# Normalised rows and a product of Wq and Wk ahead of the scores, in a perceiver block

## The edit

The layer-normalised rows are now formed on VectorE and turned on TensorE, in place of a turned copy of x from memory. Each row of the turned Wq gets its mean taken off and bq added, the turned rows get 1/256 added (a normalised row has the sum zero, so that this product is x_hat Wq + bq), and Wq and Wk are multiplied with each other before the rows come in. The attention weights of the FFN are read ahead of Wk, on the same queue. The products of the attention bias stand between the products of the prelude. Low parts of turned chunks 2 and 4 go from GpSimd to VectorE, and the low parts of the rows of chunk 6 go to GpSimd, those of chunk 5 to VectorE. The orders of all engines are changed in many places, also in the cross-attention steps, the self-attention and the FFN, and the bias before the last GELU of tile 0 is added by VectorE in place of a product of a row of ones. The diff, cut to its core:

```diff
-        TURNED_LOW_POOL, ROWS_LOW_POOL = (2, 4, 5, 6, 7), (1, 2, 7, 5)
-        TURNED_LOW_DVE, ROWS_LOW_DVE = (1, 3), (3, 4, 6)
+        TURNED_LOW_POOL, ROWS_LOW_POOL = (5, 6, 7), (1, 2, 6, 7)
+        TURNED_LOW_DVE, ROWS_LOW_DVE = (1, 2, 3, 4), (3, 4, 5)
...
             load_x_rows()
-            load_x_turned()
-            load_bq()
+            load_vectors()
+            load_weight(attnw_sb, 5, D, ld_attnw)
+            load_wk()
             load_turned(0)
             load_turned(1)
             load_turned(2)
             load_ctx(0)
             load_turned(3)
...
-            load_vectors()
-            load_weight(attnw_sb, 5, D, ld_attnw)
             load_ctx(1)
...
             def x_rstd():
-                pool.wait_ge(stats_ready, 1)
+                pool.wait_ge(stats_ready, 2 * TT + 1)
                 nc.gpsimd.tensor_tensor(rstd[:], var_eps[:], neg_half[:, 0:TT], ALU.pow).then_inc(rstd_ready, 1)
...
             x_rstd()
-            low_turned(2)
             low_rows(1)
             low_rows(2)
-            low_turned(4)
             low_turned(5)
             low_turned(6)
             low_turned(7)
+            low_rows(6)
             low_rows(7)
-            clear_v()
-            low_rows(5)
+            ln_power(0)
             k_power(0)
             q_power(0)
-            ln_power(0)
+            clear_v()
             ln_power(1)
...
-            def project_x(e):
-                pe.wait_ge(ld_wq, 16)
-                pe.wait_ge(ld_xT, 16)
+            def turn_x(t):
+                pe.wait_ge(consts, 5)
+                pe.wait_ge(x_hat_ready, t + 1)
                 for c in range(DC):
-                    mm(qx_bank[e][:, 0:TOK], wq_sb[:, c, e * P:(e + 1) * P], xT[:, c], start=(c == 0), stop=False)
-
-            def minus_sums():
-                pe.wait_ge(warm_ready, 2)
-                pe.wait_ge(ld_wq, 16)
+                    last = transpose(x_bank[t][:, c * P:(c + 1) * P], x_hat[:, t, c * P:(c + 1) * P])
+                last.then_inc(x_turned, 1)
+
+            def fold_weights(part):
+                pe.wait_ge(ld_wk, 16)
+                if part == 0:
+                    pe.wait_ge(wq_shifted_act, 1)
+                else:
+                    pe.wait_ge(wq_shifted_dve, 1)
+                for c, e in (((0, 0), (1, 0)), ((0, 1),), ((1, 1),))[part]:
+                    last = mm(fold_bank[c][:, 0:DX], wq_sb[:, e, c * P:(c + 1) * P], wkT[:, e], start=(e == 0),
+                              stop=(e == DC - 1), skip_group_check=True)
+                if part:
+                    last.then_inc(fold_done, 1)
+
+            def fold_x(c):
+                pe.wait_ge(folded[c], 1)
+                for t in range(TT):
+                    pe.wait_ge(xT_ready[t], 1)
+                for d in range(DC):
+                    last = mm(g_bank[d][:, 0:TOK], fold_sb[:, c, d * P:(d + 1) * P], xT[:, c], start=(c == 0),
+                              stop=(c == DC - 1))
+                    if c == DC - 1:
+                        last.then_inc(g_done, 1)
+
+            def bias_scores():
                 for c in range(DC):
-                    last = mm(sums_bank[0:1, 0:D], minus_col[:], wq_sb[:, c], start=(c == 0), stop=(c == DC - 1))
-                last.then_inc(sums_done, 1)
-
-            def turn_stats():
-                pe.wait_ge(stats_ready, 3)
-                pe.wait_ge(consts, 5)
+                    pe.wait_ge(folded[c], 1)
                 for t in range(TT):
-                    last = mm(tok_bank[0:2, t * P:(t + 1) * P], mean_std[:, t], ident[:], start=True, stop=True)
-                last.then_inc(tok_done, 1)
-
-            def centre_q(e):
-                pe.wait_ge(sums_ready, 1)
-                pe.wait_ge(ld_bq, 16)
-                pe.wait_ge(tok_ready, 1)
-                mm(qx_bank[e][:, 0:TOK], row_pair[0:2, e * P:(e + 1) * P], tok_pair[0:2, :], start=False,
-                   stop=True).then_inc(qx_done, 1)
-
-            def fold_k(d):
-                pe.wait_ge(ld_wk, 16)
-                for e in range(DC):
-                    pe.wait_ge(qx_ready[e], 1)
-                    last = mm(g_bank[d][:, 0:TOK], wkT[:, e, d * P:(d + 1) * P], qx[:, e], start=(e == 0),
-                              stop=(e == DC - 1))
-                last.then_inc(g_done, 1)
-
-            def bias_scores():
-                pe.wait_ge(ld_wk, 16)
-                pe.wait_ge(tok_ready, 1)
-                for t in range(TT):
-                    for e in range(DC):
-                        pe.wait_ge(qx_ready[e], 1)
-                        last = mm(prep_bank[:, t:t + 1], qx[:, e, t * P:(t + 1) * P], wkT[:, e, D:DX], start=(e == 0),
-                                  stop=(e == DC - 1))
+                    pe.wait_ge(xT_ready[t], 1)
+                    for c in range(DC):
+                        last = mm(prep_bank[:, t:t + 1], xT[:, c, t * P:(t + 1) * P], fold_sb[:, c, D:DX], start=(c == 0),
+                                  stop=(c == DC - 1))
                 last.then_inc(qbk_done, 1)
-
-            def turn_rstds():
-                pe.wait_ge(stats_ready, 4)
-                pe.wait_ge(consts, 5)
-                for t in range(TT):
-                    last = mm(turn_bank[0:1, t * P:(t + 1) * P], score_scale[:, t:t + 1], ident[:], start=True, stop=True)
-                last.then_inc(rstd_row_done, 1)
-
-            def spread_rstds():
-                pe.wait_ge(rstd_row_ready, 1)
-                mm(spread_bank[:, 0:TOK], ones_row[0:1, :], rstd_row[0:1, :], start=True, stop=True).then_inc(rstd_all_done, 1)
...
-                    for b in range(JB // 2):
-                        whole_scores(b)
+                    whole_scores(0)
...
-            def whole_scores(b):
-                for c in range(DC):
-                    pe.wait_ge(g32_ready, c + 1)
-                    last = mm(S_bank[0][:, b], t0[:, c, b * P:(b + 1) * P], g32[:, c], start=(c == 0), stop=(c == DC - 1))
+            def whole_scores(c):
+                pe.wait_ge(g32_ready, c + 1)
+                for b in range(JB):
+                    last = mm(S_bank[0][:, b], t0[:, c, b * P:(b + 1) * P], g32[:, c], start=(b % 2 == 0 and c == 0),
+                              stop=(c == DC - 1), skip_group_check=True)
                 return last
...
-                    for b in range(JB // 2, JB):
-                        last = whole_scores(b)
-                    last.then_inc(s_done, 1)
+                    whole_scores(1).then_inc(s_done, 1)
...
-            minus_sums()
-            project_x(0)
-            turn_stats()
-            turn_rstds()
-            project_x(1)
-            centre_q(0)
-            centre_q(1)
-            spread_rstds()
-            fold_k(0)
-            fold_k(1)
+            fold_weights(0)
+            fold_weights(1)
+            turn_x(0)
+            turn_x(1)
+            fold_weights(2)
+            attn_bias()
+            fold_x(0)
+            fold_x(1)
             bias_scores()
             scores_high(0)
             scores_low(0)
...
             turn_max(0)
-            attn_bias()
             scores_low(4)
...
             weigh(0, 0)
             weigh(0, 2)
-            scores_high(7)
             weigh(1, 0)
-            scores_low(7)
             weigh(1, 1)
             weigh(1, 2)
             weigh(2, 0)
+            scores_high(7)
             weigh(2, 1)
+            scores_low(7)
             weigh(2, 2)
             weigh(3, 0)
             weigh(3, 1)
+            weigh(3, 2)
             turn_max(1)
-            weigh(3, 2)
             weigh(4, 0)
...
             weigh(12, 0)
             weigh(12, 1)
-            turn_an(0)
             weigh(12, 2)
             weigh(13, 0)
-            xattn_out(0)
             weigh(13, 1)
             weigh(13, 2)
+            turn_an(0)
             weigh(14, 0)
+            weigh(14, 1)
+            xattn_out(0)
+            weigh(14, 2)
+            weigh(15, 0)
             turn_x1(0)
-            weigh(14, 1)
-            weigh(14, 2)
-            project_k(0)
-            project_q(0)
-            weigh(15, 0)
             weigh(15, 1)
             weigh(15, 2)
+            project_k(0)
+            turn_an(1)
+            project_q(0)
+            xattn_out(1)
             project_v(0)
-            turn_an(1)
+            turn_rstd(0)
+            turn_x1(1)
             turn_k(0)
-            turn_rstd(0)
             turn_q(0)
-            xattn_out(1)
+            project_k(1)
             self_scores(0, 0)
...
             first(0, 0, 0)
+            first(0, 0, 1)
             turn_x2(1)
-            first(0, 0, 1)
+            first(0, 1, 0)
+            first(0, 1, 1)
+            turn_h(0, 0)
             x_attn(1)
-            first(0, 1, 0)
-            turn_h(0, 0)
+            turn_h(0, 1)
+            second(0, 0, 0)
+            second(0, 0, 1)
+            second(0, 1, 0)
             turn_xa(1)
-            first(0, 1, 1)
+            second(0, 1, 1)
```

(252 more changed lines are left out.)

89 lines of the change are left out of this document (29 added, 60 removed).

## The computation

```python
def xattn(q_in, k_v, Wq, bq, Wk, bk, Wv, bv):
    q = q_in @ Wq + bq
    k = k_v @ Wk + bk
    v = k_v @ Wv + bv
    sim = einsum('bid,bjd->bij', q, k) * 256 ** -0.5
    return softmax(sim) @ v

x = x + xattn(layernorm(x), ctx, ...)      # x is 256 x 256, ctx is 4096 x 256
x = x + self_attention(layernorm(x), ...)  # 16 heads, groups of 64 rows, RMS norm of q and k
x = x + ffn(x, ...)                        # attn_w after a LayerNorm, 8 experts of width 1024, next_w
```

## Baseline

| | before |
|---|---|
| median of 3 runs | 117.33 us (116.93 to 118.01) |
| the profiled execution, its time and its span | 117.27 us, span 115.5 us |
| TensorE products, busy | 109.0 us (94%) |
| TensorE weight loads, busy | 85.1 us (74%) |
| VectorE, busy | 75.9 us (66%) |
| ScalarE, busy | 58.9 us (51%) |
| GpSimd, busy | 31.3 us (27%) |
| chain that ended last | TensorE 74%, VectorE 15%, ScalarE 5%, issue 4% |
| HBM read, mean rate | 29.50 MB, 258 GB/s |

### Its profile

The page is one execution under the profiler, slowest core; times in us unless marked ns, Lnnn a source line. Parts: engine busy times, 40 slices in busy tenths (PEclk is TensorE's granted clock), DMA queues, the critical chain, the costliest instruction groups (busy, mean ns, idle before and its releaser), DMA issues.

```text
span 115.5 us, 2468 instructions
## 1 busy us (share of the span) xinstructions
PE 109.0 (94%) x926; PEld 85.1 (74%) x926; DVE 75.9 (66%) x194; ACT 58.9 (51%) x102; POOL 31.3 (27%) x34
## 2 busy tenths in 40 slices
PE   5999999999999999979999999989988999999990
PEld 2346989999999799959999988778776253276450
DVE  3441783658999999999979958876876443401231
ACT  4118566779559995757984564266165110050010
POOL 6120745889501839900000041120020200000000
PEclk9999999999999999999999999999999999999998
DMA  1999999938957089660799999999999900000002
GB/s 35 393 410 402 352 334 382 391 126 304 380 181 273 7 258 383 176 275 6 221 380 423 420 422 416 431 420 426 413 416 416 373 21 0 0 0 6 0 11 80
DMA packets 8734, 29.90 MB, mean 259 GB/s; under 512 B 914, under 2 KB 2580, under 8 KB 7700
## 3 DMA queue, kind: packets, MB, share of 16 engines
q1 hardware_dynamic: 8436, 29.24, 66.1%
q10 hardware_dynamic: 288, 0.53, 1.2%
HBM read 29.50 MB, written 0.26 MB: 258 GB/s over the span
## 4 chain that ended last, share of the span: by engine, by line
PE 74%; DVE 15%; ACT 5%; issue 4%; DVEq 0%; ACTq 0%
PE psum L692 13%; PE psum L541 7%; PE psum L854 6%; PE psum L875 6%; PE psum L619 4%; PE psum L545 4%; PE psum L623 4%; PE psum L641 3%; PE psum L629 3%; DVE wide_a L1531 3%; DVE head_max L1527 2%; PE psum L812 2%; PE psum L896 2%; PE psum L837 2%; PE psum L554 2%
## 5 line engine op out<-in xcount | busy, mean ns | idle before, releaser
L483 POOL TENSOR_TENSOR t_hl<-raw_turned,t_hl 128x1024 fp32r<-128x1024 f32 x5 | 12.6, 2533 | 12.9 <-ACT t_hl L1057 12.9
L501 POOL TENSOR_TENSOR root<-base,neg_half 128x1 f32<-128x1 f32 (+1 forms) x8 | 4.6, 585 | 38.5 <-DVE base L1488 21.8
L619 PE MATMUL psum<-gH,t_hl 128*128 128x256 f32 x56 | 11.6, 289 | 0.2 <-issue 0.2
L623 PE MATMUL psum<-gL,t_hl 128*128 128x256 f32 x56 | 11.3, 283 | 0.0
L1369 DVE TENSOR_TENSOR block_max<-psum,block_max 128x512 f32<-128x512 f32 x12 | 8.3, 690 | 3.1 <-ACT sc_first L1092 2.4
L692 PE MATMUL psum<-c_last,pH 128*128 128x258 f32 (+1 forms) x64 | 9.7, 289 | 0.0
L619 PEld LDWEIGHTS psum<-gH,t_hl 128*128 128x128 f32 x56 | 8.8, 191 | 0.7 <-issue 0.6
L623 PEld LDWEIGHTS psum<-gL,t_hl 128*128 128x128 f32 x56 | 8.7, 192 | 0.0
L692 PEld LDWEIGHTS psum<-c_last,pH 128*128 128x128 f32 x64 | 8.5, 189 | 0.1
L641 PE MATMUL psum<-gH,t_hl 128*128 128x256 f32 x56 | 8.1, 287 | 0.0
L854 PE MATMUL psum<-w_slots,xaT 128*32 128x512 f32 x64 | 7.9, 598 | 0.0
(11 more groups left out here) (189 smaller groups left out, 242.5 us busy)
## 6 DMA issues: line engine op xcount, KB each, us to landing
w_slots<-in_L_ffn_w SPq DMA_DIRECT2D x16, 1024.0 KB, 9.9
raw_turned<-in_ctx_turned SPq DMA_DIRECT2D x7, 512.0 KB, 6.9
raw_ctx<-in_ctx_rows SPq DMA_DIRECT2D x7, 512.0 KB, 6.1
w_slots<-in_b_rows SPq DMA_DIRECT2D x2, 512.0 KB, 14.7
wqkv_sb<-in_weights SPq DMA_DIRECT2D x1, 768.0 KB, 5.7
t<-in_ctx_turned SPq DMA_DIRECT2D x1, 512.0 KB, 6.1
c<-in_ctx_rows SPq DMA_DIRECT2D x1, 512.0 KB, 8.7
wkT<-in_wk_turned ACTq DMA_DIRECT2D x1, 257.0 KB, 4.6
```

What stands on the lines that cost most here:

```text
L483: nc.gpsimd.tensor_tensor(tL[:, k % T_RING], rawT[:, k % RAW_RING], tH[:, k % T_RING].bitcast(F32), ALU.subtract).then_inc(turned_low_pool, 1)
L619: mm(S_bank[k % 2][:, b], tH[:, k % T_RING, c, b * P:(b + 1) * P], gH[:, c], start=(b % 2 == 0 and c == 0), stop=False, skip_group_check=True)
L623: mm(S_bank[k % 2][:, b], tH[:, k % T_RING, c, b * P:(b + 1) * P], gL[:, c], start=False, stop=False, skip_group_check=True)
```

## Timing with the edit

Change in run time: -2.8%.

The changed kernel took 114.21 us (median of 4 runs) against 117.35 us for the kernel before in the same session: a ratio of 0.9719, with a 95% interval of 0.9671 to 0.9766, so 2.8% faster. The execution profiled there took 119.35 us, 4.5% over the median, and the ratio leaves it out as a slow one. So most lines of the profile after are from a second session of the same kernel, whose profiled execution took 114.98 us with a span of 113.3 us. That session gave 114.63 us against 116.99, a ratio of 0.9784 (0.9737 to 0.9830). The experiments ran in that second session and in a third, in which the kernel before took 117.62 us and the changed kernel was not run.

What follows compares the result with a forecast made beforehand. TensorE was taken to bound the first 14 us and stay busy behind them: scores 1.5 us earlier plus 0.84 us of moved bias products, 2.3 to 2.4 us, less 0.3 for VectorE, gave 115.3 us, range 114.0 to 117.1.

Steps and rivals of the forecast that it cites:

- The main cause: Prelude: a shorter TensorE list ahead of the first scores, which would begin near 12.8 us, 1.5 us earlier.
- The length of the new list: Prelude on TensorE: 6.06 us of products by rows of the same shapes, plus 0.4 us of waiting for copies.
- Wk as the start of the list: Prelude: TensorE's list can start only once Wk, now fourth among the loads, is there; taken as 6.3 us.
- The 0.84 us for moving the attention-bias products: Behind the first scores: these products leave their old place at 29 us, counted as 0.84 us gained.
- The 0.3 us taken off for VectorE: Middle stretch: VectorE, busy 40.8 of 44 us, takes two more low parts of 1.21 us; 0.3 us lost.
- its case for a slower kernel: Low parts delay maxima and exponentials, and the first tile's output product starts later: 118.4 us; slower by over 1%, chance 0.12.
- The end: End of the kernel: nothing for the reordering; second bias product off the last chain, but finish(0) ahead of the last products.

## Review

### Why the prediction was right in its direction, and where its sum was off

The forecast was 115.3 us, 2.0 us faster; measured were 114.21 us, 3.1 us faster, which is inside its range of 114.0 to 117.1, near the lower end. The main cause of the gain is a shorter list of TensorE products before the first scores: 8.31 us before, 5.89 us after.

**The main cause was forecast rightly.** The 2.42 us that the list lost are more than any other term. With four products that nothing reads, 1.73 us, put into that list, it grew by 1.73 us, the stretch from the first scores to the last sum stayed at 97.54 us, and the kernel took 116.05 us. With the new prelude and all orders behind it as in the kernel before, it took 115.10 us, against 116.99 for the kernel before and 114.63 for the whole change in the same session.

**The length of the new list was over-estimated by 0.57 us.** The prediction had 6.06 us of products and 0.4 us of waiting for copies, 6.46 us; it took 5.89. The four turns of the normalised rows took 0.44 us, not 0.59, and no gap was left, because the attention-bias products filled it: with these 0.83 us taken out of the list it became only 0.53 us shorter.

**Wk as the start of the list was right as a mechanism in most of the traces, and its time varied.** The prediction had the list start when Wk lands, at 6.3 us. Wk was there at 7.16 us in the trace of the changed kernel, at 7.78 with the FFN's old order, and soon enough for a start at 6.18 with the new prelude and the old orders behind it, all three with the same order of loads. The runs of the first session, with spans of 112.2 to 112.5 us, had no trace that I could read the start from; with the 100.2 us from first scores to the end of the span (113.3 less 13.09) they would have had their scores at 12.0 to 12.3 us, and so a list starting at 6.1 to 6.4 (an estimate). Near that time a second condition takes over, which the prediction had only as a wait between products: ScalarE's centring of Wq. With Wk read ahead of the attention weights the centring ended at 6.19 us and the list started at 6.30, though Wk was there before.

**The 0.84 us for moving the attention-bias products was wrong: this step failed.** The prediction counted them in full as time gained behind the scores, where they had stood at the first maxima. Put back to that place in the changed kernel (113.96 us), they cost 0.25 us there, since a wait of TensorE for VectorE shrank from 0.67 us to none, and save 0.53 us in the prelude: the move itself loses 0.28 us. With the later orders of the kernel before, their move gained nothing: from the first scores to the second turn of the maxima it took 35.94 us with them and 35.94 us without them, as TensorE waited 0.43 us for the first maxima where it had not waited, and 0.44 us in place of 0.20 at the scores of chunk 7. (Between the first scores and the last sum these two traces differ by 0.22 us, 98.49 and 98.27, which comes later, in the self-attention.) Here, products taken out of TensorE's list ahead of a wait for VectorE were mostly given back as a longer wait.

**The 0.3 us taken off for VectorE had the wrong sign.** The prediction feared that VectorE, with two more low parts, would pace the middle. TensorE does wait for VectorE with the new prelude and the old orders (the 0.43 us), but there the low parts of chunks 2 and 4 are still on GpSimd, so they are not the reason. The new orders, with these low parts on VectorE, take that wait and the one of 0.44 us away: 97.54 against 98.27 us from scores to last sum, 0.73 us faster. The prediction gave these orders nothing. Which of the many moves does it was not taken apart. That the first row tile's output product starts later, which the prediction had in its case for a slower kernel, cost nothing that can be seen: the whole stretch from scores to the FFN is 0.65 us shorter than with the old orders.

**The end came out as forecast, but by two effects that cancel:** nothing was forecast, 0.09 us was measured between the FFN's first product and the last sum. The prediction had the second bias product off the last chain. It is still on it (0.62 us at 107.47 us); the product saved is that of tile 0, 0.62 us, and TensorE idles 0.57 us before its last product instead.

Together, for an ordinary start of Wk: 2.4 us from the list and 0.95 us from behind the scores, less 0.2 us for the later start, is 3.2 us; the first session measured 3.1. The forecast of 2.0 us was short by the 0.57 us of the list and by 0.4 us behind the scores, where it had 0.84 less 0.3, and 0.95 was measured. That this second miss is not larger is luck: 0.84 us was counted for a move that gave little or nothing there, and nothing for orders that gave 0.73.

### What to carry to other kernels

When one engine runs a fixed list without gaps before the main stage, its length can be worth its full price (here 1.73 us more in the list took nothing off the 97.54 us behind it), and the sum by rows of the same shape came out within 0.6 us. A product moved out of a later stage is worth only what the next wait in that stage does not give back: look for the next idle bracket behind its old place before counting it. And where a list starts with a load, the landing of that load moves the time: here it came 3.8 to 7.0 us after its issue in executions that issued the same loads in the same order.

### What the runs showed of the hardware

**A VectorE operation on one column lasted until a GpSimd operation ended.** At the second maxima, the update of the running maximum (`top`, 128 x 1) runs once per row tile. In the changed kernel, by the timeline (GpSimd and VectorE; the VectorE row sums both operations):

```profile
44.44 2.20 POOL L470 TENSOR_TENSOR c_last<-raw_ctx,c_last 128x1024 fp32r<-128x1024 f32 x1
...
45.26 1.65 DVE L1357 SCALAR_TENSOR_TENSOR top<-own_max,qbk_sb,top 128x1 f32<-128x1 f32 x2
...
47.85 0.48 PE L631 MATMUL psum<-diagonal,ones_sq 128*128 128x256 f32 x1 [0.67 <-DVE diagonal L1374]
```

The shortest, median and longest of the two, in ns, in the changed kernel:

```profile
L1357 DVE SCALAR_TENSOR_TENSOR top<-own_max,qbk_sb,top x2: 222/808/1394, 45.3 to 46.7; 128x1 f32<-128x1 f32 x2
```

One took 222 ns, the other 1394, from 45.26 to 46.65; GpSimd's low part ended at 46.64. With the attention-bias products put back at the first maxima:

```profile
41.34 4.57 POOL L470 TENSOR_TENSOR c_last<-raw_ctx,c_last 128x1024 fp32r<-128x1024 f32 x2 [2.67 <-ACT c_last L1025]
...
45.19 1.00 DVE L1357 SCALAR_TENSOR_TENSOR top<-own_max,qbk_sb,top 128x1 f32<-128x1 f32 x2
```

Here GpSimd ended at 45.91 us and the held operation (743 ns) at 45.93, and TensorE did not wait for the diagonals at all. That is 0.65 us of hold less and 0.67 us of TensorE's wait less. Counted from the first scores, VectorE reached this update 0.90 us later than in the changed kernel (33.07 against 32.17 us) and was through with it only 0.25 us later (34.07 against 33.82). So the 0.83 us of bias products cost 0.25. In the kernel before, too, the two ends fall together (48.85 and 48.86 us, a hold of 1434 ns). At the first maxima the form that has own_max as its only tensor input beside a scalar per row (TENSOR_SCALAR, 128 x 1) took 215 ns while a GpSimd operation of 2.41 us ran beside it. The ends agree within 0.02 us in all eight traces, but no run took the GpSimd operation away, so the hold is read and not tested. By the Trainium skill, SBUF — State Buffer, "Who interferes with whom", a VectorE instruction with two inputs in SBUF contends with a GpSimd instruction that reads SBUF, and the port pair that they share is an exclusive lock. The later form reads the two tensors own_max and top, and these traces agree, with 1394 and 743 ns where the free ones took 222 and 220.

**In one execution a late load cost twice, through the clock.** In the profiled execution of the first session Wk landed only at 9.18 us, and TensorE idled for 3.9 us. The windows of that trace (stretch, length, then busy us of TensorE's products and weight loads, VectorE, ScalarE and GpSimd, the granted clock, and the loads):

```profile
5.30:9.20 3.90, 0.02 (x1) 0.00 (x0) 2.87 (x14) 0.87 (x3) 0.70 (x1) 0.76 1.00 388
9.22:12.16 2.94, 2.94 (x7) 2.27 (x8) 0.00 (x0) 0.00 (x0) 0.00 (x0) 0.50 1.05 388
12.16:14.90 2.74, 2.74 (x16) 2.56 (x15) 1.42 (x5) 2.27 (x4) 0.00 (x0) 0.63 0.50 196
14.90:17.51 2.61, 2.61 (x17) 2.40 (x18) 2.00 (x3) 0.99 (x3) 0.00 (x0) 1.00 0.33 75
```

The granted clock was 0.50 of full speed (1.2 of 2.4 GHz) when the list started, and the first products, 1.57 us in most of the other traces, took 2.94. The list took 8.29 us in place of 5.89. So a load that was 2.02 us later than in the other trace moved the first scores by 4.42 us, from 13.09 to 17.51; the rest of the kernel was the same (97.50 us to the last sum). In that other trace the gap before the list was 0.66 us and the clock stayed full, and it did so behind a gap of 1.79 us too, in the trace with the FFN's old order, where the first products took 1.57 us. The case of the low clock is a single execution.

**Why Wk's landing varies stays open.** In traces with the same order of loads it took 3.8, 4.4, 4.6, 5.0, 5.6 and 7.0 us from its issue, while the attention weights ahead of it on the queue took 3.3 to 3.7 us. No run here tells why.
